# A Mamba prologue regrouped: one convolution tap on ScalarE, the maximum joined with the correction, and two PSUM banks for the turned inputs

## The edit

In the prologue alone, (1) the first of the four convolution taps, with the bias, is computed by ScalarE instead of VectorE, and each SiLU follows the first tap of the next tile in ScalarE's order; (2) the maximum of the softplus is no longer an operation of its own: it reads PSUM and adds the correction in one VectorE operation, which stands behind the correction, and the closing sum of each tile loses one addition; (3) the turned inputs of the four tiles go to the two banks in turn instead of all to one; (4) ScalarE computes one decay ahead of the copies of the turned inputs, and the other five behind the first four products with B. The file's cut diff:

```diff
@@ -308,6 +308,10 @@
         skip_done, y_used = sem("skip_done"), sem("y_used")
         g_full, g_ready, o_full, o_used = sem("g_full"), sem("g_ready"), sem("o_full"), sem("o_used")
 
+        def dtx_bank(k, c):
+
+            return 0 if k else c % 2
+
         with nc.Block() as block:
             @block.sync
             def _(sp):
@@ -400,7 +404,7 @@
 
                 def transpose_dtx(k, c):
 
-                    out = bank(0, dtxt_ready, k * CI + c + 1)
+                    out = bank(dtx_bank(k, c), dtxt_ready, k * CI + c + 1)
                     pe.wait_ge(dtx_ready, k * CI + c + 1)
                     for t in range(TC):
                         ins = pe.transpose(out[:, t * P:(t + 1) * P], DTX[:, c, t * P:(t + 1) * P], g.ident[:, :])
@@ -530,6 +534,12 @@
                 def root(lo, hi):
                     act.activation(std[:, lo:hi], mv[:, lo:hi, 1], ACT.Sqrt, bias=g.eps[:, 0:1]).then_inc(std_ready, 1)
 
+                def first_tap(c):
+
+                    act.wait_ge(in_full, c + 1)
+                    act.activation(DT[:, 0, c, :], PS[6 + c % 2][:, :], ACT.Identity, bias=conv_b[:, c:c + 1],
+                                   scale=conv_w[:, c, DC - 1:DC]).then_inc(tap_ready, 1)
+
                 def silu_x(k, c):
 
                     if k:
@@ -574,7 +584,7 @@
                 def keep_dtx(k, c):
 
                     act.wait_ge(dtxt_full, k * CI + c + 1)
-                    act.activation(DTXT[:, k % 2, :, c * P:(c + 1) * P], PS[6][:, :].rearrange("p (t n) -> p t n", t=TC),
+                    act.activation(DTXT[:, k % 2, :, c * P:(c + 1) * P], PS[6 + dtx_bank(k, c)][:, :].rearrange("p (t n) -> p t n", t=TC),
                                    ACT.Copy).then_inc(dtxt_ready, 1)
 
                 def keep_gated(k, t):
@@ -609,25 +619,29 @@
                     keep_columns(0, j)
                 act.wait_ge(var_ready, 2)
                 root(TC, NT)
-                for c in range(CI):
-                    silu_x(0, c)
+                act.wait_ge(loaded_small, 16 * 6)
+                first_tap(0)
+                for c in range(1, CI):
+                    first_tap(c)
+                    silu_x(0, c - 1)
+                silu_x(0, CI - 1)
                 keep_rows(0)
                 keep_b(0)
                 for c in range(CI):
                     magnitude(0, c)
-                act.wait_ge(loaded_small, 16 * 6)
                 act.activation(nA[:, :, :], nA[:, :, :], ACT.Exp).then_inc(na_ready, 1)
                 act.wait_ge(na_ready, 1)
                 act.mul(nA[:, :, :], nA[:, :, :], -1.0).then_inc(na_ready, 1)
                 for c in range(CI):
                     logarithm(0, c)
                 act.wait_ge(na_ready, 2)
-                for G in range(AR):
-                    decay(G)
+                decay(0)
                 for c in range(CI):
                     keep_dtx(0, c)
                 for t in range(TC):
                     times_b(0, t)
+                for G in range(1, AR):
+                    decay(G)
 
                 for k in range(NK):
                     for p in range(NU):
@@ -689,11 +703,16 @@
 
                     o, x = DT[:, k % 2, c, :], PS[6 + c % 2]
                     w = conv_w[:, c, DC - 1 - j:DC - j]
+                    if j == 0 and k == 0:
+                        return
                     if j == 0:
                         dve.wait_ge(in_full, k * CI + c + 1)
                         ch.add(dve.tensor_scalar(o, x[:, :], w, conv_b[:, c:c + 1], ALU.mult, ALU.add))
                         return
-                    ch.sync()
+                    if j == 1 and k == 0:
+                        dve.wait_ge(tap_ready, c + 1)
+                    else:
+                        ch.sync()
                     if j == DC - 1 and k % KB == 0:
                         dve.tensor_copy(tail[:, c, :], x[:, W - DC + 1:W])
                     ins = dve.scalar_tensor_tensor(o[:, j:W], x[:, 0:W - j], w, o[:, j:W], ALU.mult, ALU.add)
@@ -719,14 +738,16 @@
                     dve.wait_ge(exp_ready, c + 1)
                     fix(dve.tensor_scalar(DTX[:, c, :], EA[:, c, :], 1.0, 1.0, ALU.add, ALU.subtract))
                     dve.tensor_tensor(DTX[:, c, :], EA[:, c, :], DTX[:, c, :], ALU.subtract).then_inc(corr_ready, 1)
+                    dve.wait_ge(corr_ready, c + 1)
+                    dve.scalar_tensor_tensor(DT[:, 0, c, :], PS[6 + c % 2][:, :], 0.0, DTX[:, c, :], ALU.max,
+                                             ALU.add).then_inc(relu_ready, 1)
 
                 def finish_first(c):
 
                     dve.wait_ge(log_ready, c + 1)
-                    dve.wait_ge(corr_ready, c + 1)
-                    fix(dve.tensor_tensor(DTX[:, c, :], DTX[:, c, :], EA[:, c, :], ALU.add))
+                    dve.wait_ge(relu_ready, c + 1)
                     o = DT[:, 0, c, :]
-                    dve.tensor_tensor(o, o, DTX[:, c, :], ALU.add).then_inc(dt_ready, 1)
+                    dve.tensor_tensor(o, o, EA[:, c, :], ALU.add).then_inc(dt_ready, 1)
                     dve.wait_ge(dt_ready, c + 1)
                     dve.tensor_tensor(DTX[:, c, :], o, XS[:, c, :], ALU.mult).then_inc(dtx_ready, 1)
 
@@ -785,10 +806,7 @@
                 for t in range(TC):
                     normalize(1, t)
                 for c in range(CI):
-                    rectify(0, c)
-                    if c:
-                        correct_first(c - 1)
-                correct_first(CI - 1)
+                    correct_first(c)
                 for c in range(CI):
                     finish_first(c)
 
```

More of the change, by code:

```diff
@@ L295, in mamba @@
         edge_step, edge_ready, edge_added = sem("edge_step"), sem("edge_ready"), sem("edge_added")
-        conv_step, xs_ready = sem("conv_step"), sem("xs_ready")
+        conv_step, xs_ready, tap_ready = sem("conv_step"), sem("xs_ready"), sem("tap_ready")
         xp_full, xp_ready, bt_full, bt_ready = sem("xp_full"), sem("xp_ready"), sem("bt_full"), sem("bt_ready")
```

## The computation

```python
xz = hidden_states @ in_proj_w.T
x, z = jnp.split(xz, 2, axis=-1)
xc = conv_general_dilated(xc, conv_w, padding=[(D_CONV - 1, 0)], feature_group_count=D_INNER) + conv_b   # 4 taps
x = silu(xc)
A = -jnp.exp(A_log)
dt, Bm, C = jnp.split(x @ x_proj_w.T, [DT_RANK, DT_RANK + D_STATE], axis=-1)
dt = softplus(dt @ dt_proj_w.T + dt_proj_b)
def step(h, ins):
    dA = jnp.exp(dt_t[:, :, None] * A)
    h = dA * h + dt_t[:, :, None] * B_t[:, None, :] * x_t[:, :, None]
    y = jnp.einsum('bdn,bn->bd', h, C_t)
```

## Baseline

| | us |
|---|---|
| median of 3 runs (lowest to highest) | 1896.73 (1893.15 to 1897.22) |
| the profiled execution's own span | 1892.4 |
| first stage, convolution on VectorE, start of the first tap to end of the last | 14.46 to 27.10 |
| copy of the projected rows begins on ScalarE | 28.91 |
| softplus: first absolute value to the first logarithm | 30.82 to 39.73 |
| closing sums of the four tiles on VectorE (12 operations) | 40.39 to 48.70 |
| ScalarE: six decays, with the gaps between them | 43.23 to 49.96 |
| ScalarE: four copies of the turned inputs | 49.86 to 55.84 |
| first scan begins | 59.76 |

### Profiler output for the unedited kernel

One profiled execution on the slowest core, in us unless ns is written; L12 is line 12 of the kernel. 1 busy time (PEld: TensorE's weight loads), 2 busy tenths in 40 slices (PEclk: granted clock), 3 DMA queues, 4 the chain that ended last, 5 costly groups with the idle time before them and its releaser, 6 DMA issues. The chain is left out here.

```text
span 1892.4 us, 29021 instructions
## 1 busy us (share of the span) xinstructions
PE 1546.2 (82%) x10076; PEld 1291.6 (68%) x10076; DVE 1124.3 (59%) x2239; ACT 894.9 (47%) x1583; POOL 889.9 (47%) x740
## 2 busy tenths in 40 slices
PE   4787878888968985957089998989696799989994
PEld 1566566667746885954058888876585688878883
DVE  7667879769857965546844555446856533323323
ACT  4797786989734444626042335535233422222221
POOL 0489697899832326930001126021000626596473
PEclk8799998999989996987569999989897899989997
DMA  3011001011030035613000000011004531233035
GB/s 127 4 43 46 23 24 46 23 46 45 24 104 1 1 124 189 205 63 102 1 1 1 1 1 2 1 61 30 1 1 156 185 89 68 76 133 119 29 123 203
DMA packets 54570, 119.12 MB, mean 63 GB/s; under 512 B 14448, under 2 KB 35443, under 8 KB 46884
## 3 DMA queue, kind: packets, MB, share of 16 engines
q1 hardware_dynamic: 45556, 84.38, 13.0%
q0 software_dynamic: 8448, 32.91, 5.4%
q10 hardware_dynamic: 432, 0.03, 0.0%
HBM read 92.78 MB, written 24.43 MB: 62 GB/s over the span
## 5 line engine op out<-in xcount | busy, mean ns | idle before, releaser
L867 POOL TENSOR_TENSOR HC<-H,CB 128x512 f32<-128x512 f32 x256 | 321.3, 1280 | 98.6 <-DVE H L767 87.5
L448 PE MATMUL ps<-ident,UT 128*128 128x128 f32 x1024 | 165.8, 287 | 45.0 <-DVE H L767 25.8
L448 PEld LDWEIGHTS ps<-ident,UT 128*128 128x128 f32 x1024 | 122.6, 146 | 112.3 <-DVE H L767 46.6
L594 ACT ACTIVATE UT<-DTXT,BT 128x512 f32<-128x512 f32 x256 | 181.9, 713 | 29.6 <-PE ps L448 29.1
L767 DVE TENSOR_TENSOR_SCAN H<-dA,ps 128x512 f32<-128x512 f32 x128 | 152.0, 1211 | 61.3 <-PE ps L448 47.9
L604 ACT ACTIVATE dA<-DT,nA 128x512 f32<-128x512 f32 x256 | 182.0, 712 | 10.2 <-DVE H L767 7.4
L767 DVE TENSOR_TENSOR_SCAN H<-dA,HL,ps 128x512 f32<-128x512 f32 x128 | 158.4, 1269 | 26.3 <-PE ps L448 22.1
L457 PE MATMUL ps<-ident,HC 128*128 128x128 f32 x1024 | 156.8, 281 | 16.4 <-POOL HC L867 14.8
L2252 DVE TENSOR_TENSOR f_XN<-f_XN,ps 128x1024 f32<-128x1024 f32 x39 | 47.6, 1221 | 163.6 <-PE ps L160 163.6
L457 PEld LDWEIGHTS ps<-ident,HC 128*128 128x128 f32 x1024 | 121.7, 145 | 24.4 <-POOL HC L867 23.5
L158 PE MATMUL ps<-f_W,f_DIT 128*128 x312 | 129.0, 414 | 8.8 <-POOL f_W L1958 7.1
(11 more groups left out here) (548 smaller groups left out, 4271.4 us busy)
## 6 DMA issues: line engine op xcount, KB each, us to landing
CB<-m_c_rows SPq DMA_DIRECT2D x16, 1024.0 KB, 4.7
f_w<-in_f_w SPq DMA_DIRECT2D x16, 1024.0 KB, 5.3
f_stage<-in_f_w POOLq DMA_DIRECT2D x15, 1024.0 KB, 5.3
f_stage<-in_f_w SPq DMA_DIRECT2D x9, 1024.0 KB, 5.7
f_xn_rows<-f_XN SPq DMA_DIRECT2D x8, 512.0 KB, 10.8
f_W<-f_y_rows SPq DMA_DIRECT2D x4, 1024.0 KB, 8.9
f_rows_in<-f_DI SPq DMA_DIRECT2D x23, 128.0 KB, 2.5
f_DI<-f_rows_in SPq DMA_DIRECT2D x23, 128.0 KB, 3.3
```

The source lines that it names most:

```text
L448: ins = pe.transpose(PS[4 + G % UR][:, t * P:(t + 1) * P], UT[:, n % 2, t, c * P:(c + 1) * P], g.ident[:, :])
L594: act.activation(UT[:, N % 2, t, :], DTXT[:, k % 2, t, :], ACT.Copy, scale=BT[:, k % 2, t, n:n + 1]).then_inc(ut_ready, 1)
L867: pool.tensor_tensor(HC[:, y, :], H[:, s, :], CB[:, n // 4 % CR, n % 4, :], ALU.mult).then_inc(hc_ready, 1)
```

## On the chip

The edit hardly moved the run time (-0.35%).

| | before | after |
|---|---|---|
| median of 20 executions (lowest to highest), us | 1897.10 (1893.15 to 1904.44) | 1892.07 (1886.01 to 1896.93) |
| the profiled execution's span, us | 1892.4 | 1888.2 |
| ratio of the times, 95% interval | | 0.9965 [0.9954, 0.9976] |
| first scan begins, us | 59.76 | 52.17 |

The kernel became 0.35% faster: 6.6 us by the ratio (0.0035 x 1897.1), with an interval of 4.6 to 8.7; the two medians lie 5.0 apart. The prologue itself is 7.59 us shorter.

The account below looks back on a forecast made before the run. The prediction took the prologue until the first scan as a chain of waits whose savings count at the end. Its terms, 2.0 + 5.5 - 0.9 = 6.6 us with softplus at 0, gave 1890.1 us, range 1886.0 to 1895.2.

Parts of the forecast that it names:

- the prologue is a chain whose length counts in full: Prologue up to the first scan at 59.76: a chain of waits; what it loses the end should lose too.
- Convolution: Convolution of chunk 0 in the prologue: with the first tap moved to ScalarE, the last tap comes 2.0 us earlier.
- Softplus: Softplus in the prologue: bank freed later, first logarithm 2.4 us later, closing sums 1.4 instead of 2.06 per tile; 0 for VectorE.
- Turning: End of the prologue: with one decay and two banks, the last copy ends at about 50.3 instead of 55.84, 5.5 us.
- Start of the loop: Behind the prologue: five decays delay the next chunk's columns by 1.6 us relative to the first scan; 0.9 charged.
- The way to the other side: Into the loop: TensorE stays at 1.2 GHz, some 20 steps cost 10 us, ending at 1900; slower had chance 0.06.

## Afterwards

### Why the prediction was right

The kernel was forecast to become 6.6 us faster, at 1890.1 us in a range of 1886.0 to 1895.2. It measured 1892.07 against 1897.10, and a ratio of 0.9965 [0.9954, 0.9976], which is 6.6 us. The main cause of the gain is the end of the prologue: ScalarE no longer computes six decays before it copies the first turned input. The order of decays and copies alone brought the first scan from 59.76 to 54.61 us, 5.15 of the 7.59 that the prologue lost, and a ratio of 0.9967.

The mechanism was right in the main, but that forecast and ratio meet at 6.6 is luck. In the profiles the terms are 1.9 for the convolution, 0.4 instead of 0 for the softplus, 5.3 instead of 5.5 for the turning, and a charge of 0.05 to 0.34 instead of 0.9: 7.3 to 7.5 in sum. The interval of the ratio, 4.6 to 8.7 us, holds both sums and cannot tell them apart.

**That the prologue is a chain whose length counts in full.** The runs bear it out in the main: nothing runs under it, GpSimd and the scans wait for its end. Over the change and the eleven variants of it the first scan came 0.6 to 10.4 us earlier, 80.6 in sum, and the measured ratios amount to 68 us in sum (each 1 minus the ratio, times 1897), some 84%. What the remainder is stays open; each single ratio is uncertain by 2 to 4 us. An earlier first scan need not be kept, either: with twelve matmuls added to the change in TensorE's idle stretches it came 2.01 earlier, but the fifth only 0.20.

**Convolution, 2.0 forecast.** With the first tap alone on ScalarE the first scan began 1.89 earlier. The saving is less than the four taps of 0.80, because the first tap of the third tile must wait for the bank and a matmul (0.60 of idle time on VectorE; ScalarE itself was free, 0.77 before that tap, so the SiLU ahead of it in its order cost nothing) and the first tile gains nothing: its tap still begins when the matmul ends, 14.36 us instead of 14.46. With the projected x of the last two tiles in banks of their own the idle time went and the copy of the projected rows came 0.68 earlier, counted from VectorE's first operation, but behind it 0.62 was lost again.

**Softplus, a later logarithm (2.4) against shorter sums, together 0 forecast.** Both sides are real and nearly cancel. The first logarithm was 2.5 later counted from the rows; the closing sums shrank from 8.31 to 5.40. Counted from the copy of the projected rows to the first scan, the join alone gained 0.41 (30.44 instead of 30.85), and taken out of the complete change it cost 0.43 (25.59 instead of 25.16). Its price is the bank, not the arithmetic: with the dt of two tiles in banks that stand empty, the first scan began at 50.01 instead of 52.17. Of the 3.3 that the logarithms then gained, 1.1 was lost to VectorE, whose corrections became the next limit.

**Turning, 5.5 forecast, by "one decay and two banks".** The size was right: the last copy ended 1.87 behind the last product instead of 7.14, 5.3 less. The sharing was not told apart. The prediction named both parts together; the runs show that the second bank gives 0.08 without the join (nothing, counted from the copy of the rows) and 2.21 with it. One bank serves a tile every 1.80. VectorE's products come every 2.06 with closing sums of three operations, so one bank is enough, and every 1.33 with two operations, so it isn't. Without the second bank the join would even be a loss: the complete change with one bank had its first scan at 54.38, while the order alone (54.61), less the 1.89 of the first tap, makes an estimated 52.7 with one bank and no join. That combination was not run.

**Start of the loop, a charge of 0.9.** This term was too large. ScalarE's copies of the next chunk's columns did come 1.5 later relative to the first scan, as forecast (0.78 behind it before, 2.31 after), but the projection that needs them waited only 0.20, and from the first scan to the fifth it took 7.78, against 7.44 and 7.73 in two profiles of the kernel before: a charge of 0.05 to 0.34, where that kernel varies by 0.29 by itself. At the fifth scan the kernel after is 7.25 ahead of the one profile and 7.49 ahead of the other.

**The way to the other side, a clock that stays low into the loop.** It did not happen: in both kernels the granted clock was 0.50 up to the first scan and came back to 1.00 3.4 us behind it (at 63.2 us before and 55.5 after). Over the 41 us from about the first scan on it was 0.93, against 0.91 before.

**What the profiles alone would have told wrongly.** The two profiled spans differ by 4.2 only, mainly because the scans took 463.9 us in the one and 459.2 in the other. In further profiles this stretch took 456.9 in the unchanged kernel and between 458.8 and 465.5 in eleven variants, without a tie to how the loop starts: a kernel in which only the convolution was changed had 463.8. Whether the kernel before is really shorter there, as its two profiles suggest, or drew two short ones, is open; the interval of the ratio (4.6 to 8.7 us) holds the 7.3 to 7.5 and would also hold a small loss in the loop.

### What to carry to other kernels

In a prologue that nothing covers, first look for work at the head of a queue that only a later step needs: moving five of six decays behind the copies brought the first scan 5.15 us earlier without taking away an instruction. Joining an operation that releases a buffer with a later one saves arithmetic and pays with the release, so look for a free buffer before joining; the empty one was worth 2.16 here, at the first scan. Whether double buffering helps is told by two periods, that of the producer (2.06 or 1.33) and that of the buffer's round (1.80), and another part of the same change can move the one across the other. Count a gain between two landmarks of the profile that enclose the change, and look again some steps behind the second: here 0.54 of an apparent gain of 0.60 lay ahead of the change, and 1.8 of another one of 2.01 was gone four scans later.

### What the runs showed of the hardware

The clock of TensorE in the prologue follows its own work: with twelve matmuls more in its idle stretches the granted clock was 1.00 instead of 0.50 from 34 to 53 us, a turn of four 128x128 blocks took 0.63 instead of 1.09, and the first scan began 2.01 earlier, although the kernel did more. Once it fell in spite of work, though: at 30.6, when TensorE had had no gap since 27.5; it came back at 34.0. Too many fillers backfire, the more so when they start at the low clock: in the kernel with the dt of two tiles in empty banks, nine of them took 11.0 us and put the first turn from 40.38 to 44.30, though the first scan only from 50.01 to 50.83.

The clock row of a profile can mislead at the start of a kernel. It gives 1.00 there in both kernels, but TensorE's weight loads of the same block in the convolution of the kernel after say otherwise:

```profile
13.20 0.34 PEld L367 LDWEIGHTS ps<-XT,w_in 128*128 128x128 f32 x1 [0.52 <-issue]
14.05 0.34 PEld L367 LDWEIGHTS ps<-XT,w_in 128*128 128x128 f32 x1 [0.52 <-issue]
14.73 0.19 PEld L367 LDWEIGHTS ps<-XT,w_in 128*128 128x128 f32 x1 [0.34 <-issue]
15.16 0.19 PEld L367 LDWEIGHTS ps<-XT,w_in 128*128 128x128 f32 x1 [0.24 <-issue]
```

So TensorE ran at its lower level until about 14.5 us. VectorE's first operation of the convolution began between 14.90 and 15.44 in the kernels with the first tap on ScalarE; that the moment at which the clock rises makes this spread is likely, but not shown.

The time from the first to the last of the 256 scans varied by 8.6 us (456.9 to 465.5) between profiles whose instructions there are nearly the same, and by 2.3 between two profiles of one kernel. The start of the first scan agreed with what had been worked out from the timelines within 0.3 us in ten of eleven changed kernels. For a change of a prologue that start is the sharper measure, and the time to it from the copy of the projected rows, 30.85 in three profiles, is sharper still.
